# A transformer kernel on one core: token shift by SBUF transfer instead of matrix products, q's unit scale folded into the softmax mask step, and a re-planned order

### What is the reference?

```python
x = layernorm(x + attention(x))            # 8 x 512 x 128; 16 q heads in 8 groups, causal, head size 64
for l in range(2):                         # "feed-forward" of two layers, on 8 sequences of 512
    h = shift_token(x)                     # second half of the 128 columns comes from the row before
    q, k, v = split(h @ wqkv[l])           # 8 heads of 64
    q, k = l2norm(q) * qs, l2norm(k) * ks  # t / clip(norm(t), 1e-12)
    q, k = rotary_xpos(q, k)
    x = x + local_attention(8 * q, k, v) @ wo[l]      # window 64 and the one before
    h = layernorm(shift_token(x)) * lg + lb
    a, g = split(h @ w1 + b1)              # hidden 341
    x = x + (a * gelu(g)) @ w2 + b2
x = layernorm(x_before_layers + x)
```

### What does the change do?

The shift by one row is done by transfers within SBUF on the SP queue, one or two for each tile, into a third 64-column part of `x2`; TensorE's `shift_b` and VectorE's `norm` go, and GpSimd's `norm_b` takes both halves (128 columns) in one instruction a tile. The scaling of q by its inverse length goes from GpSimd to the factor that VectorE's masked-minimum instruction already takes (a column instead of the constant -1; the sign moves into k's table). Lengths, powers and rotation sums of q and k are separate steps; the floor 1e-24 is taken by a small reduction and not by a `tensor_scalar`; `EPS` is added a column at a time. The planner gets lags for each pair of engines, other durations and other preferences, so the order of steps changes on every engine.

```diff
-LAG = {"pe": 230, "act": 230, "dve": 180, "pool": 130, "sp": 2300}
+LAG = {"pe": {"pe": 0, "act": 205, "dve": 255, "pool": 200, "sp": 200},
+       "act": {"pe": 80, "act": 60, "dve": 131, "pool": 170, "sp": 100},
...
-HURRY = {("act", "a_k"): -100, ("act", "a_q"): 100, ("act", "b_exp"): -400, ("act", "b_gelu"): 1500, ("act", "b_h"): 400,
+HURRY = {("act", "a_k"): -100, ("act", "a_q"): 100, ("act", "a_turn"): -100, ("act", "a_value"): 200, ("act", "b_exp"): -400,
...
+            def x_shift(l, n):
+                t = n % NT
+                sp.wait_ge(x2_ready, nth("dve", "b_wo", (l, n)))
+                sp.wait_ge(x_hat_ready, nth("pool", "b_norm", (l, (n - 3) // GROUP)))
+                sync.dma_start(x2[1:P, l, t, 2, :], x2[0:P - 1, l, t, 1, :]).then_inc(x_shifted[l][t], 16)
+                if t < NT - 1:
+                    sync.dma_start(x2[0:1, l, t + 1, 2, :], x2[P - 1:P, l, t, 1, :]).then_inc(x_shifted[l][t + 1], 16)
...
-            def shift_b(l, g):
-                n = GROUP * g
-                o = n % 4
-                pe.wait_ge(x2_ready, nth("dve", "b_wo", (l, n + GROUP - 1)))
-                bank, = claim("b_shift", l, g)
-                mm(bank[:, 0:GROUP * E], shift_m[:], x2[:, l, o:o + GROUP, E:P], start=True, stop=True)
-                if n % NT:
-                    mm(bank[:, 0:E], last_m[:], x2[:, l, (o - 1) % 4, E:P], start=False, stop=True, skip_group_check=True)
-                mm(bank[:, E:GROUP * E], last_m[:], x2[:, l, o:o + GROUP - 1, E:P], start=False, stop=True,
-                   skip_group_check=True).then_inc(shifted, 1)
...
+                dve.wait_ge(rnorm_q, nth("pool", "b_inverse_q", (l, n)))
...
-                                             -1.0, 3.0e38, ALU.add, ALU.min, b_negmax[:, a, o:o + 1]).then_inc(b_max_ready, 1)
+                                             rnorm[:, a, 0, 2 * c + s:2 * c + s + 1], 3.0e38, ALU.add, ALU.min, b_negmax[:, a, o:o + 1]).then_inc(b_max_ready, 1)
...
-                link(vec.tensor_reduce(ssq[:, a, :], sq[:].rearrange("p s h e -> p (s h) e"), AX.X, ALU.add))
-                vec.tensor_scalar(ssq[:, a, :], ssq[:, a, :], 1e-24, None, ALU.max).then_inc(ssq_ready, 1)
+                vec.tensor_reduce(ssq[:, 1, :, 0], sq[:, 1, :, :], AX.X, ALU.add).then_inc(summed_k, 1)
+                dve.wait_ge(summed_k, nth("dve", "b_length_k", (l, n)))
+                vec.tensor_reduce(length[:, 1, :], ssq[:, 1, :, :], AX.X, ALU.max).then_inc(length_k, 1)
...
             def stats(l, g):
                 o, a = GROUP * g % 4, PLACE[l, GROUP * g] % 4
+                for k in range(GROUP):
+                    dve.wait_ge(x_shifted[l][o + k], shift_count(GROUP * g + k))
...
-                    last = vec.bn_stats(st_b[:, a + k, 6:12], bank[:, k * E:(k + 1) * E])
+                    last = vec.bn_stats(st_b[:, a + k, 6:12], x2[:, l, o + k, 2, :])
...
-                vec.tensor_scalar(ve_b[:, a:a + GROUP], mv_b[:, a:a + GROUP, 1], EPS, None, ALU.add).then_inc(var_b_ready, 1)
-
-            def norm(l, g):
...
-                    last = vec.tensor_scalar(x_hat[:, k, E:P], bank[:, k * E:(k + 1) * E], mv_b[:, a + k, 0:1], rs_b[:, a + k:a + k + 1],
-                                             ALU.subtract, ALU.mult)
-                last.then_inc(x_hat_dve, 1)
+                    last = vec.tensor_scalar(ve_b[:, a + k:a + k + 1], mv_b[:, a + k, 1:2], EPS, None, ALU.add)
+                last.then_inc(var_b_ready, 1)
...
-            def rotation_sum(l, n):
+            def rotation_sum(l, n, s):
                 a = PLACE[l, n] % 2
+                return gp.tensor_tensor(r1[:, a, s, :, :], r1[:, a, s, :, :], r2[:, s, :, :], ALU.add)
...
-                for s in range(2):
-                    last = gp.tensor_tensor(r1[:, a, s, :, :], r1[:, a, s, :, :], rnorm[:, a, s * HB:(s + 1) * HB].unsqueeze(2).broadcast_to([P, HB, E]),
-                                            ALU.mult)
-                last.then_inc(unit_ready, 1)
+                gp.tensor_tensor(r1[:, a, 1, :, :], r1[:, a, 1, :, :], rnorm[:, a, 1, :].unsqueeze(2).broadcast_to([P, HB, E]),
+                                 ALU.mult).then_inc(unit_ready, 1)
...
-                    last = gp.tensor_scalar(x_hat[:, k, 0:E], x2[:, l, o + k, 0:E], mv_b[:, a + k, 0:1], rs_b[:, a + k:a + k + 1],
+                    last = gp.tensor_scalar(x_hat[:, k, :].rearrange("p (h e) -> p h e", h=2), x2[:, l, o + k, 0:3:2, :], mv_b[:, a + k, 0:1], rs_b[:, a + k:a + k + 1],
                                             ALU.subtract, ALU.mult)
-                last.then_inc(x_hat_pool, 1)
+                last.then_inc(x_hat_ready, 1)
```

More of the change, by code:

```diff
@@ L34 @@
 PROBS, PROB_TS, V_RING = 3, 2, 6
+FLOOR = 1e-24
 BANKS, LATE = 8, 14
@@ L72 @@
 Step = namedtuple("Step", "engine name args ns after mode frees")
-LAG = {"pe": 230, "act": 230, "dve": 180, "pool": 130, "sp": 2300}
-SWITCH, TABLES, SHY, PULL = 97, 1283, 0, 0.00871
-HURRY = {("act", "a_k"): -100, ("act", "a_q"): 100, ("act", "b_exp"): -400, ("act", "b_gelu"): 1500, ("act", "b_h"): 400,
[L76 to L81, removed]
+LAG = {"pe": {"pe": 0, "act": 205, "dve": 255, "pool": 200, "sp": 200},
+       "act": {"pe": 80, "act": 60, "dve": 131, "pool": 170, "sp": 100},
+       "dve": {"pe": 110, "act": 112, "dve": 100, "pool": 170, "sp": 100},
+       "pool": {"pe": 60, "act": 80, "dve": 80, "pool": 130, "sp": 100},
+       "sp": dict.fromkeys(("pe", "act", "dve", "pool", "sp"), 2900)}
+SWITCH, TABLES, SHY, PULL = 97, 1283, 0, 0.00835
+HURRY = {("act", "a_k"): -100, ("act", "a_q"): 100, ("act", "a_turn"): -100, ("act", "a_value"): 200, ("act", "b_exp"): -400,
+         ("act", "b_gelu"): 1500, ("act", "b_h"): 300, ("act", "b_turn_qk"): 100, ("dve", "a_y"): -100, ("dve", "b_gate"): 900,
+         ("dve", "b_h"): 100, ("dve", "b_norm"): 200, ("dve", "b_turn_qk"): 200, ("dve", "b_w2"): 500,
+         ("dve", "end_stats"): -300, ("dve", "tables"): 1700, ("pe", "b_ffn"): 100, ("pe", "b_scores"): 100,
+         ("pe", "b_turn_qk"): 100, ("pool", "a_deviation"): -100, ("pool", "a_norm"): 100, ("pool", "a_scale"): 100,
+         ("pool", "b_deviation"): -100, ("pool", "end"): 900, ("pool", "end_deviation"): -1800, ("pool", "x_res"): 900}
 FULL, HALF, COLS, QUARTER = "128x128", "64x128", "128x64", "64x64"
@@ L131, in make_plan @@
                     step("dve", "a_max", (*u, h), np_ * (1.03 * K + 77), [("pe", "a_scores", u), prob_free])
-                    step("act", "a_exp", (*u, h), np_ * (0.84 * K + 276), [("dve", "a_max", (*u, h))], "exp")
+                    step("act", "a_exp", (*u, h), np_ * (0.85 * K + 277), [("dve", "a_max", (*u, h))], "exp")
                 step("dve", "a_inverse", u, 85, [("act", "a_exp", (*u, 1))])
-                step("pool", "a_scale", u, 2 * (262 + 0.86 * K) if np_ == 1 else 2100, [("dve", "a_inverse", u)])
+                step("pool", "a_scale", u, 2 * (210 + 0.895 * K) if np_ == 1 else 1998, [("dve", "a_inverse", u)])
                 step("pe", "a_turn", u, 122 * np_ * (i + 1), [("pool", "a_scale", u), prob_t_free], HALF,
@@ L142, in make_plan @@
             step("pe", "a_out", t, 1785, [("act", "a_value", (b, i, end))], FULL, [[("dve", "a_y", t)]])
-            step("dve", "a_y", t, 930, [("pe", "a_out", t), ("pool", "x_res", (b,)), ("pool", "a_norm", two_back)])
-            step("pool", "a_deviation", t, 530, [("dve", "a_y", t)])
-            step("pool", "a_norm", t, 380, [("pool", "a_deviation", t), ("sp", "end", ((n - 2 * NT) // GROUP,))])
+            step("dve", "a_y", t, 941, [("pe", "a_out", t), ("pool", "x_res", (b,)), ("pool", "a_norm", two_back)])
+            step("pool", "a_deviation", t, 600, [("dve", "a_y", t)])
+            step("pool", "a_norm", t, 762, [("pool", "a_deviation", t), ("sp", "end", ((n - 2 * NT) // GROUP,))])
     for place, (l, n) in enumerate(SEQUENCE):
@@ L158, in make_plan @@
         step("pe", "b_v", k, 858, ready + [("pe", "b_value", two_ahead)], FULL, [[("act", "b_v", k)]])
[L159 to L162, removed]
+        step("act", "b_square_q", k, copy_ns("act", 512), [("pe", "b_q", k), before and ("dve", "b_length_q", before)])
@@ L163, in make_plan @@
+        step("dve", "b_turn_k", k, 1196, [("pe", "b_k", k), ("dve", "tables", (l,)), before and ("pool", "b_rotated_k", before)])
+        step("act", "b_square_k", k, copy_ns("act", 512), [("pe", "b_k", k), ("dve", "b_turn_k", k), before and ("dve", "b_length_k", before)])
+        step("dve", "b_turn_q", k, 1196, [("pe", "b_q", k), ("act", "b_square_q", k), before and ("pool", "b_rotated_q", before)])
         step("act", "b_v", k, copy_ns("act", 512), [("pe", "b_v", k)])
-        step("sp", "b_v", k, 150, [("act", "b_v", k)])
@@ L165, in make_plan @@
[L165 to L169, removed]
+        step("sp", "b_v", k, 900, [("act", "b_v", k)])
@@ new lines, in make_plan @@
+        for s in "kq":
+            step("dve", "b_length_" + s, k, 735, [("act", "b_square_" + s, k), before and ("pool", "b_inverse_" + s, before)])
```

(82 more changed lines are left out.)

91 lines of the change are left out of this document (43 added, 48 removed).

### What does the profiler show before the change?

How to read it: one execution, slowest core, us unless ns; L and a number is a source line. 1 busy time by engine, 2 the same in 40 slices (tenths; PEclk the granted TensorE clock), 3 DMA queues, 4 the chain that set the end, 5 groups by cost and what they waited for, 6 DMA issues and landing times.

```text
span 1263.6 us, 40694 instructions
## 1 busy us (share of the span) xinstructions
PE 1206.6 (95%) x15584; PEld 931.2 (74%) x15584; DVE 1054.6 (83%) x3824; ACT 995.8 (79%) x3098; POOL 991.2 (78%) x893
## 2 busy tenths in 40 slices
PE   8999999999999999999899999999999999998866
PEld 7678777877777777778677877777777777776655
DVE  6787998988887997898878989789897988969764
ACT  5786988898778887888588798878787878867653
POOL 3676997789767897779868889678986897978783
PEclk9999999999999999999899999999999999999979
DMA  6000000010000010000100001010000000000000
GB/s 214 18 11 23 19 19 18 15 27 19 15 19 22 19 27 15 10 23 18 27 6 22 20 18 27 15 23 14 15 19 23 10 23 11 22 20 22 13 15 18
DMA packets 21617, 29.50 MB, mean 23 GB/s; under 512 B 2864, under 2 KB 11952, under 8 KB 21296
## 3 DMA queue, kind: packets, MB, share of 16 engines
q1 hardware_dynamic: 20992, 26.11, 8.2%
q10 hardware_dynamic: 432, 0.79, 0.2%
HBM read 10.11 MB, written 2.10 MB: 10 GB/s over the span
## 4 chain that ended last, share of the span: by engine, by line
PE 75%; DVE 15%; POOL 5%; issue 3%; ACT 2%; DMA 1%; POOLq 0%; DVEq 0%; ACTq 0%
PE psum L600 10%; PE psum L573 10%; PE psum L735 6%; PE psum L586 6%; PE psum L672 4%; PE psum L609 4%; PE psum L700 4%; PE psum L548 4%; PE psum L645 4%; PE psum L707 3%; PE psum L743 3%; PE psum L640 3%; PE psum L635 3%; PE psum L556 2%; PE psum L563 2%
## 5 line engine op out<-in xcount | busy, mean ns | idle before, releaser
L779 ACT ACTIVATE prob<-prob,negmax 128x512 f32<-128x512 f32 (+3 forms) x512 | 284.8, 559 | 19.3 <-DVE negmax L915 17.4
L915 DVE CUSTOM_DVE_ANT_0 prob<-psum,causal 128x512 f32<-128x512 f32 (+3 forms) x512 | 232.9, 482 | 29.0 <-PE psum L573 27.2
L1101 POOL TENSOR_SCALAR prob<-prob,rowinv 128x384 f32<-128x384 f32 (+1 forms) x256 | 161.6, 645 | 90.8 <-DVE rowinv L921 90.1
L834 ACT ACTIVATE b_prob<-b_prob,b_negmax 128x128 f32<-128x128 f32 x512 | 199.1, 395 | 2.5 <-DVE b_negmax L987 2.4
L1128 POOL TENSOR_TENSOR rnorm<-ssq,minus_half 128x16 f32<-128x16 f32 x64 | 187.1, 2924 | 6.0 <-DVE ssq L995 5.3
L573 PE MATMUL psum<-k_t,q_t 64*128 64x384 f32 (+3 forms) x1024 | 183.2, 460 | 4.2 <-ACT sq L811 1.3
L600 PE MATMUL psum<-prob_t,v 128*64 128x128 f32 x2560 | 176.7, 278 | 4.4 <-issue 1.8
L1123 POOL TENSOR_TENSOR r<-r 128x1024 f32<-128x1024 f32 x64 | 151.7, 2370 | 29.2 <-DVE r L954 29.1
L600 PEld LDWEIGHTS psum<-prob_t,v 128*64 128x64 f32 x2560 | 136.6, 137 | 35.7 <-issue 17.3
L1143 POOL TENSOR_TENSOR b_prob<-b_prob,b_rowinv 128x1024 f32<-128x1024 f32 x64 | 121.5, 1898 | 33.1 <-DVE b_rowinv L1000 32.7
L1104 POOL TENSOR_TENSOR prob<-prob,rowinv 128x512 f32<-128x512 f32 x96 | 98.1, 1044 | 57.8 <-DVE rowinv L921 57.6
(11 more groups left out here) (103 smaller groups left out, 2889.9 us busy)
## 6 DMA issues: line engine op xcount, KB each, us to landing
vb_mid<-vb SPq DMA_DIRECT2D x112, 128.0 KB, 2.3
x_t<-in_x_t SPq DMA_DIRECT2D x8, 256.0 KB, 3.7
x_n<-in_x SPq DMA_DIRECT2D x8, 256.0 KB, 2.8
out<-x SPq DMA_DIRECT2D x16, 128.0 KB, 1.8
wqkv<-in_wqkv SPq DMA_DIRECT2D x1, 1536.0 KB, 10.7
w<-in_w SPq DMA_DIRECT2D x1, 682.0 KB, 12.4
wq<-in_wq ACTq DMA_DIRECT2D x2, 256.0 KB, 4.4
wout<-in_wout SPq DMA_DIRECT2D x1, 512.0 KB, 6.1
```

The source lines that it names most:

```text
L779: last = af(pr, pr, ACT.Exp, bias=negmax[:, k % 4, o:o + 1], scale=-1.0, accum_out=rowsum[:, k % 4, o:o + 1])
L834: last = af(pr, pr, ACT.Exp, bias=b_negmax[:, a, o:o + 1], scale=-1.0, accum_out=b_rowsum[:, a, o:o + 1])
L915: vec.tensor_tensor_reduce(prob[:, k % PROBS, h, p * K:(p + 1) * K], bank[:, p * K:(p + 1) * K], causal[:, S - K:S], -E ** -0.5, 3.0e38, A ...
L1101: last = gp.tensor_scalar(pr, pr, rowinv[:, k % 4, h:h + 1], 1.0, ALU.mult, ALU.mult)
```

### How long did it take before?

| what | value |
|---|---|
| median of 3 runs | 1264.86 us (1263.92 to 1265.68) |
| profiled execution, its own time | 1265.46 us |
| its span | 1263.6 us, 40694 instructions |
| PE (TensorE products) busy | 1206.6 us, 95% |
| DVE (VectorE) busy | 1054.6 us, 83% |
| ACT (ScalarE) busy | 995.8 us, 79% |
| POOL (GpSimd) busy | 991.2 us, 78% |
| chain that ended last, by engine | PE 75%, DVE 15%, POOL 5%, issue 3%, ACT 2%, DMA 1% |
| transfers SBUF to SBUF (`vb_mid<-vb`) | 112, 2.3 us from issue to landing |

### Faster or slower?

Run time went down by 3.8%.

The changed kernel takes 1216.15 us (1215.44 to 1217.02) against 1264.59 us before: ratio 0.9616, interval 0.96 to 0.9633, so 48.4 us or 3.8% faster. The forecast was 1239 us with a range of 1220 to 1257. The profiled execution has a span of 1214.9 us.

The account below looks back on a forecast made before the run. TensorE was taken to bound the kernel, busy 97% from 110 to 1200 us. The terms -17.6 (shift), -10 (idle time) and +2 (transfer) summed to -26 us, giving 1239 us, range 1220 to 1257.

Parts of the forecast that it names:

- the transfer's longer way: SBUF transfer of 2.3 us where the product took 0.6 us, delaying each group's norm; about 2 us lost, at the end.
- The shift's time on TensorE: Shift products taken off TensorE: 32 groups at an estimated 0.55 us each, 17.6 us gained.
- Little else on TensorE changes: On TensorE, beside the shift's 17.6 us, the forecast expected little other change in its work; no size given.
- Idle time: TensorE idles 30 us mid-kernel and 22 us in the last 64 us; about a fifth, 10 us, expected back.
- None of that is on TensorE's path: GpSimd's -67 and +14 us and VectorE's dropped floors and norms were held off TensorE's path while it is fed.
- The order as a risk alone: New order on all engines, late transfers: TensorE starved 1.5 us more per group, +48 against -18, about 1290 us; slower 0.11.

### Why was the prediction wrong?

The forecast had the direction, and 26 us where 48.4 us were measured. It was built of three terms: the shift's products off TensorE (17.6 us), idle time of TensorE won back by lighter GpSimd and VectorE steps (10 us), and the transfer's longer way (2 us lost).

- *The shift's time on TensorE* was sized well. The products that went held the engine for 18.4 us by their issue times, and TensorE, busy 1206.6 us of 1263.6, is the bound. When products of 17.6 us in all were put back into the changed kernel it took 13.3 us longer.
- *"Little else on TensorE changes"* is the step that failed. TensorE's busy time fell by 36.4 us, from 1206.6 to 1170.2, twice the shift. The new lists change the form of TensorE's tile (the rows and columns of the array that a product takes) 115 times less; at 93 ns for each change that is 10.7 us. The Trainium skill, TensorEngine Tiling (Array Packing), Key Properties, says that changing the tiling mode drains TensorE; the trace agrees, 205 ns to the next product where it is 112 without a change. And the granted clock is on the lower of its two levels, 1.2 instead of 2.4 GHz, for 27.8 us before and 10.2 us after, with 20.9 and 6.7 us of TensorE's busy time; products of 256 columns follow each other by 427 ns there and by 216 ns elsewhere, so about half of that time is the clock's price, an estimate of 7 us less after than before. With the shift's 18.4 us these make 36 us of the 36.4 us measured. This is an account from the two traces; neither part was switched off alone.
- *Idle time* of TensorE fell by 12.3 us, from 57.0 to 44.7, where 8 us net were expected: right in size, and 10 us of it at the end, after 1160 us. Whether the lighter steps or the new order won it is not told apart.
- *"None of that is on TensorE's path"*, said of the lighter steps of GpSimd, was wrong for the order that the change has. With a multiplication of 1.05 us put back on GpSimd ahead of each of the 64 scalings of k, 67 us of work, the changed kernel took 59.3 us longer, and TensorE's wait for that scaling went from 8.6 to 52.3 us. The busy share of GpSimd, 80%, does not show that; the chain that ended last does, with 24% of it on GpSimd where it was 5%.
- *The order as a risk alone.* The forecast named the new order on all engines as the strongest way to a slower kernel, some 1290 us, by transfers that land later than planned. That mechanism is real: with the shift moved to transfers and its norm to GpSimd but the old order kept, the kernel took 1300.2 us, 36 us more than before, and VectorE waited 23.6 us for the transfers where it waits 1.5 us in the changed kernel. But the order was not priced as a gain, and for the new steps it is one: planned with the planner's old numbers they took 1280.8 us, planned with the new ones 1216.2 us.

The main cause of the 48.4 us is thus steps that leave TensorE and GpSimd less to do, together with an order planned for these very steps; neither is faster alone. It shows in TensorE's busy time, 36.4 us less, and its idle time, 12.3 us less. All new steps in the old order took 1298.1 us, the old steps with the planner's new lags, durations and preferences 1305.5 us, both slower than the 1264.6 us before. The cleanest price of the steps comes from kernels planned without any preferences (the planner's table of head starts for single steps) and with the same lags: 1297.6 us with the old steps, 1270.1 us with the new ones, 27.4 us. That is close to the forecast 26 us, which may be chance, as each is one plan. What the forecast lacked is then the planner's side: 15.0 us from lags and durations (1312.6 to 1297.6 us with the old steps, no preferences), and 6.0 us because each kernel's own preferences win 54.0 us on the new steps and 48.0 us on the old ones. This split holds along one path of single plans. It stays open how much of it is the luck of one plan.

### What carries over to other kernels?

Where each engine walks a list made ahead of time, a change of steps and the plan are one change: cheaper steps left in the old lists lost 34 us here, so an edit is judged only after a new plan, and the plan's fit is worth as much as the edit. Before counting a change of an engine's work as off the path, look whether the new order leans on that engine: here the chain's share told it, the busy share did not. And compare the lists themselves: the number of changes of TensorE's tile form times what one costs is a term of the sum. So is the end time that the planner works out for its own list, before any run: it fell from 1191.6 to 1168.7 us with the change, too little, yet among the plans made with the same lags (three with the old ones, four with the new) it gave the order that was measured.

### What did the runs show of the hardware that was not expected?

The floor on VectorE, one `tensor_scalar` of 128x16, varied widely before, and the small reduction that replaces it hardly at all (count, min/median/max ns), before and after:

```profile
L995 DVE TENSOR_SCALAR ssq<-ssq x64: 174/696/2065, 55.1 to 1219.0; 128x16 f32<-128x16 f32 x64
```

```profile
L1010 DVE TENSOR_REDUCE length<-ssq x64: 170/170/172, 55.0 to 1172.0; 128x8 f32<-128x16 f32 x64
```

174 to 2065 ns became 170 to 172 ns, although the work is about the same. The trace of before shows what stretched the floor. Of the 64, 21 took 174 to 179 ns; of the 43 that took longer, 210 to 2065 ns, 42 end some 30 ns after a GpSimd instruction that had started before them. The longest (start us, length us):

```profile
994.78 2.36 POOL L1123 TENSOR_TENSOR r<-r 128x1024 f32<-128x1024 f32 x1
...
995.10 2.06 DVE L995 TENSOR_SCALAR ssq<-ssq 128x16 f32<-128x16 f32 x1
```

The Trainium skill, SBUF — State Buffer, Who interferes with whom, says that `tensor_scalar` can run in a mode that shares a port pair with GpSimd, where whoever comes second blocks for the whole instruction, and that `tensor_reduce` never does on trn2; the trace agrees in these 42 and in the reduction's even length. Not every GpSimd instruction does this: 7 of the 21 short ones ran wholly beside one that had started earlier, two of them beside a power.

A column instead of a constant as the factor of the masked minimum costs 64 ns for 128x128 elements (283 to 347 ns; 344 to 347 ns in all kernels with the column, 283 or 284 ns in all without). A power of 128x8 elements takes 1.65 us on GpSimd and one of 128x16 takes 2.92 us, so splitting it costs 0.38 us each time.
